# Four y buffers with a scatter semaphore each, index copies ahead of both indirect DMAs, and the low half of the weights subtracted in four operations

## The chip, the core and the metric

The kernel runs on one core of one Trainium2 chip. The metric is the time of one execution on the device, in microseconds (us). The core has TensorE (PE, matrix products), VectorE (DVE), ScalarE (ACT), GpSimd (POOL) and SyncE (SP, which here only issues DMAs). 16 DMA engines move the data of all queues.

## What is computed

Four batches of 512 rows of width 512. First an attention-like mask is made from `ctx_512` and added to x with its layer norm. Then comes a mixture of experts on 2,048 tokens, and the change lies in this part:

```python
x = x + xattn(ctx_512, layernorm(x), Wq, Wk, gamma_raw)
z = layernorm(x)
scores = sigmoid(z @ gate_w)                       # 16 experts
selected = top_k(scores + expert_bias, 2)          # 2 experts per token
w = scores[selected] / sum(scores[selected])
shared = silu(z @ shared_gate_w) * (z @ shared_up_w) @ shared_down_w
routed[token] += w * (silu(g) * u @ experts_down[e])   # g, u = split(z @ experts_gate_up[e])
out = x + shared + routed
```

## The kernel before

The 4,096 pairs of token and expert are sorted by expert and cut into tiles of 128 rows, each of one expert. An expert's last tile is filled up with dummy rows. With the given inputs there are 39 tiles. Ahead of them lie the attention part, the router and the shared expert, which write x plus the shared part to `out` by plain DMAs (`store_out`, L356). Then each tile goes through these steps:

- GpSimd copies the tile's token indices into `g_idx` (L465) and gathers its rows of z from HBM into `xg`, one of four buffers, with an indirect DMA (L468).
- TensorE transposes the rows into `ps_s` (L907); ScalarE copies them as `xh`, rounded to float32r (L690); VectorE subtracts and leaves the rest as `xl` (L1369).
- TensorE makes the up product with the expert's weights in three terms, high by high, high by low, low by high (L863 to L865); ScalarE applies silu (`sg`, L736), VectorE multiplies (`hb`, L1375); the result is transposed (L975), split again (`hh` L742, `hl` L1379) and goes through the down product into `ps_y`.
- ScalarE copies `ps_y` into `y2`, scaled by the row's weight (L749). `y2` has two buffers, and the copy waits until the scatter of the tile two before has landed.
- GpSimd copies the destination rows into `s_idx` (L474) and adds `y2` to `out` in HBM with an indirect DMA that accumulates (L483). An accumulating DMA reads its destination and writes it later, so two scatters in flight must not name the same row. Within an expert no token occurs twice, between experts it may.

A weight set of an expert is 128 x 3072 (gate and up, then down). It is loaded raw by SyncE into a ring of five, split into a high half by ScalarE (`split_high`, L665) and a low half by VectorE (`split_low`, L1272, one operation), three tiles ahead of its use.

Every engine runs its own queue in order, and they meet at semaphores. GpSimd's step t is: wait for the transposes of tile t, index copy and gather of tile t+4, index copy and scatter of tile t-4 (L519). The scatter of tile t waits at `y_st[1 - s]` for a count that VectorE made ahead of the loop, the table `before_i` (L1316 to L1318): 16 for each earlier scatter of the other parity that must have landed. Where tile t has another expert than tile t-1 this takes in scatter t-1; where it has the same, it is one scatter less. Tiles 0 to 2 use constants: tiles 1 and 2 wait for the scatter before them. After the loop, GpSimd scatters the last eight tiles without gathers (L535).

Of the kernel before, what the change touches and what calls it, by code (L numbers as in the profile page):

```python
# [24 lines left out]
P = 128  # L25
# [18 lines left out]
GATHERS = 4  # L44
WCOLS = KC * 2 * F + FC * H
# [45 lines left out]
def build(nc, x, ctx_in, wq_in, wk_in, gamma_in, gate_w_in, bias_in, sgate_in, sup_in, sdown_in, egu_in, edown_in, out):  # L91
    stack = ExitStack()
    with stack:
# [103 lines left out]
        before_f = sb("before_f", [1, 2, SLOT_TILES])  # L197
        before_i = sb("before_i", [1, SLOT_TILES], i32)
        evens = sb("evens", [1, SLOT_TILES + 1])


        def place(*sets):

            made = []
            for tensors in sets[:-1]:
# [24 lines left out]
             ("hl", [P, 2, F], f32r), ("y2", [P, 2, H], f32)])  # L230
# [62 lines left out]
        o_st, y_st = sem("o_st"), [sem(f"y_st{i}") for i in range(2)]  # L293
# [98 lines left out]
        def _(g):  # L392
# [23 lines left out]
            iota(evens[:], [[16, (SLOT_TILES + 1) // 2], [0, 2]])  # L416
# [46 lines left out]

            def gather(t, s):
                g.tensor_copy(g_idx[:, s:s + 1], tok_i[:, bass.ds(t, 1)]).then_inc(gi_rd, 1)  # L465
                g.wait_ge(gi_rd, t + 1)
                g.nop(nofuse=True)
                g.indirect_dma_start(out=xg[:, s, :], out_offset=None, in_=z_dram,  # L468
                                     in_offset=bass.IndirectOffsetOnAxis(ap=g_idx[:, s:s + 1], axis=0)).then_inc(g_ld[s], 16)

            def scatter(t, s4):

                s = s4 % 2
                g.tensor_copy(s_idx[:, s4:s4 + 1], row_i[:, bass.ds(t, 1)]).then_inc(si_rd, 1)  # L474
# [8 lines left out]
                g.indirect_dma_start(out=out, out_offset=bass.IndirectOffsetOnAxis(ap=s_idx[:, s4:s4 + 1], axis=0),  # L483
# [22 lines left out]
            g.wait_ge(tok_rd, 1)  # L506
            gather(0, 0)
# [11 lines left out]
            def step(t, s):  # L519
                g.wait_ge(e_tr, t + 1)  # L520
                gather(t + GATHERS, s % GATHERS)
                if isinstance(t, int) and t == 4:
                    g.wait_ge(o_st, 48)
                if not isinstance(t, int) or t >= 4:
                    scatter(t - 4, s % 4)

            first = FIRST + LAST
            for t in range(first):
                step(t, t)
            k = g.value_load(groups_i[0:1, 1:2], min_val=MIN_GROUPS - 1, max_val=GROUPS - 1)  # L530
            with g.Fori(0, GROUPS - 1) as u:
                with g.If(k - u > 0):
                    for t in range(first, first + GROUP):
                        step(GROUP * u + t, t)
            for t in range(first - 4, first + 4):  # L535
                scatter(GROUP * k + t, t % 4)
            for t in range(first + 2, first + 4):
                g.wait_ge(y_st[t % 2], 16 * (GROUP // 2) * k + 16 * (t // 2 + 1))  # L538
# [3 lines left out]
        def _(a):  # L542
# [201 lines left out]
            def copy_y(t, s, half):  # L744
# [11 lines left out]
            def step(t, s, half):  # L756
# [5 lines left out]
                if not isinstance(t, int) or t >= 3:  # L762
                    copy_y(t - 3, 1 - s, half)
            for t in range(FIRST):
                if t == 3:
                    a.wait_ge(wgt_rd, 1)
                step(t, t % 2, (t - 3) // 2)
            k = filled_groups(a)
            with a.Fori(0, GROUPS) as u:
                with a.If(k - u > 0):  # L770
                    for t in range(FIRST, FIRST + GROUP):
                        step(GROUP * u + t, t % 2, GROUP // 2 * u + (t - 3) // 2)
            tb = FIRST
            step(GROUP * k + tb, tb % 2, GROUP // 2 * k + (tb - 3) // 2)
# [3 lines left out]
            copy_y(GROUP * k + (tl - 3), (tl - 3) % 2, GROUP // 2 * k + (tl - 3) // 2)  # L778
            for t in (tb, tl):
                copy_h(GROUP * k + t, t % 2)  # L780
            for t in (tl - 2, tb, tl):
                copy_y(GROUP * k + t, t % 2, GROUP // 2 * k + t // 2)
# [3 lines left out]
        def _(pe):  # L786
# [3 lines left out]
            pe.wait_ge(consts, 14)  # L790
# [225 lines left out]
        def _(d):  # L1016
# [53 lines left out]
            d.wait_ge(consts, 14)  # L1070
# [196 lines left out]
            def split_low(e):  # L1267
# [4 lines left out]
                v.tensor_tensor(low, raw(e), high.bitcast(f32), ALU.subtract).then_inc(wl_rd, 1)  # L1272
# [160 lines left out]
```

## Time and profile before

| | us |
|---|---|
| median of 3 runs | 521.35 (518.06 to 522.28) |
| the profiled execution | 511.6 |
| its span, first to last instruction | 509.9 |
| mean granted TensorE clock in it | 0.884 |

The profile is of one execution, with times in us from the start of the span. A page lists busy time by engine, and the trace behind it answers queries: waits (who waited for whom), timelines (instructions of an engine in order of time, with the idle time before each and what ended it), windows (busy time of a stretch), DMAs (time from issue to landing). DMA_INDIRECT on POOL is the issue of a gather or scatter, that is the time in which GpSimd makes it; the data land later. In a timeline, a group in brackets is idle time and its releaser, which is inferred. The engines' busy shares over the span are PE 71%, DVE 59%, ACT 47%, POOL 50%.

### The profile page before, as it was taken

The numbers are of one execution on the slowest core, as the hardware profiler recorded it, in microseconds if no ns is written. First come the engines' busy times: TensorE is split into PE (matmuls) and PEld (weight loads), VectorE is DVE, ScalarE is ACT, GpSimd is POOL, SyncE is SP. The second block draws the span as 40 slices with busy tenths as digits, with TensorE's granted clock in tenths as the row PEclk, the third lists the DMA queues.
The fourth block names the chain that finished last, engine by engine and source line by source line (L and its number), as shares of the span: only waits on it lengthen the run. The fifth ranks groups of instructions, "written<-read, shape, count | busy, mean of one in ns | idle before, by whom it ended". The sixth has DMA issues, their size and how long they took to land. (4 is left out here: it accounts for less than half of the span.)

```text
span 509.9 us, 7845 instructions
## 1 busy us (share of the span) xinstructions
PE 362.4 (71%) x1592; PEld 254.2 (50%) x1593; DVE 300.1 (59%) x723; ACT 241.3 (47%) x469; POOL 254.5 (50%) x266
## 2 busy tenths in 40 slices
PE   3950006699918989965879999998888867787810
PEld 3310004454415566643568888776666655565600
DVE  1898988899997329997472332445628462444200
ACT  2686769275247465611423445538347432524310
POOL 2040007542435556744864565774768684575441
PEclk9995555799967999987899999999899998899975
DMA  8910000300002722101685887666769776744441
GB/s 249 381 43 0 0 0 2 145 23 0 0 0 83 252 100 103 63 2 28 199 292 130 189 213 167 165 126 162 191 141 255 236 214 198 185 78 67 62 63 21
DMA packets 31159, 61.52 MB, mean 121 GB/s; under 512 B 3040, under 2 KB 4320, under 8 KB 31136
## 3 DMA queue, kind: packets, MB, share of 16 engines
q1 hardware_dynamic: 22400, 40.81, 23.9%
q0 software_dynamic: 8736, 20.45, 20.4%
q8 instruction: 8, 0.13, 0.1%
q14 instruction: 15, 0.12, 0.1%
HBM read 42.38 MB, written 18.87 MB: 120 GB/s over the span
## 5 line engine op out<-in xcount | busy, mean ns | idle before, releaser
L483 POOL DMA_INDIRECT out<-y,s_idx x39 | 68.2, 1749 | 66.2 <-DMA out<-y,s_idx 40.0
L1369 DVE TENSOR_TENSOR xl<-ps_s,xh 128x512 fp32r<-128x512 f32 x39 | 26.9, 691 | 104.2 <-ACT xh L690 104.2
L863 PE MATMUL ps_gu<-w_high,xh 128*128 x156 | 67.0, 430 | 7.7 <-DVE xl L1369 4.8
L468 POOL DMA_INDIRECT xg<-z_dram,g_idx x39 | 56.3, 1445 | 31.0 <-POOL g_idx L465 23.1
L749 ACT ACTIVATE y<-ps_y,w_slot 128x512 f32<-128x512 f32 x39 | 26.8, 687 | 93.5 <-DMA out<-y,s_idx 80.9
L865 PE MATMUL ps_gu<-w_high,xl 128*128 x156 | 63.0, 404 | 0.0
L864 PE MATMUL ps_gu<-w_low,xh 128*128 x156 | 62.5, 401 | 0.0
L1272 DVE TENSOR_TENSOR w_low<-w_raw,w_high (+1 forms) x16 | 53.7, 3359 | 6.9 <-issue 6.8
L665 ACT ACTIVATE w_high<-w_raw (+1 forms) x16 | 44.5, 2779 | 8.6 <-DMA w_raw<-in_L_ffn_experts_down 6.2
L430 POOL TENSOR_TENSOR x_sb<-x_sb,sim x16 | 19.8, 1281 | 50.8 <-DVE sim L1204 50.8
L465 POOL COPY g_idx<-tok_i 128x1 int32 (+1 forms) x39 | 38.0, 976 | 12.9 <-DVE tok_i L1339 11.4
L863 PEld LDWEIGHTS ps_gu<-w_high,xh 128*128 128x128 f32 x156 | 30.3, 194 | 17.9 <-issue 12.8
L1082 DVE TENSOR_SCALAR_CACHE_REDUCE ctx_sb<-sim,cur 128x512 uint8<-128x512 f32 x56 | 38.1, 740 | 0.1
L863 PE MATMUL ps_y<-w_high,hh 128*128 x78 | 32.4, 416 | 6.9 <-issue 2.6
L826 PE MATMUL ps_s<-ident,sim 128*128 128x128 f32 x64 | 15.3, 419 | 26.5 <-DVE sim L1204 23.6
L444 POOL TENSOR_TENSOR hb<-sg,upc 128x256 f32<-128x256 f32 x16 | 14.7, 919 | 38.4 <-ACT upc L647 38.4
L865 PEld LDWEIGHTS ps_gu<-w_high,xl 128*128 128x128 f32 x156 | 30.4, 195 | 6.2
L864 PEld LDWEIGHTS ps_gu<-w_low,xh 128*128 128x128 f32 x156 | 30.6, 196 | 5.5
L897 PE MATMUL ps_y<-w_sh,hT 128*128 128x512 f32 x64 | 31.5, 619 | 0.0
L865 PE MATMUL ps_y<-w_high,hl 128*128 x78 | 30.6, 393 | 0.0
L864 PE MATMUL ps_y<-w_low,hh 128*128 x78 | 30.6, 392 | 0.0
L736 ACT ACTIVATE sg<-ps_gu 128x256 f32<-128x256 f32 x39 | 15.2, 390 | 30.2 <-PE ps_gu L865 30.2
(245 smaller groups left out, 816.2 us busy)
## 6 DMA issues: line engine op xcount, KB each, us to landing
w_raw<-in_L_ffn_experts_gate_up SPq DMA_DIRECT2D x16, 1024.0 KB, 6.0
w_raw<-in_L_ffn_experts_down SPq DMA_DIRECT2D x16, 512.0 KB, 6.3
x_sb<-in_x SPq DMA_DIRECT2D x4, 1024.0 KB, 9.1
z_dram<-z_sb SPq DMA_DIRECT2D x16, 256.0 KB, 2.1
out<-x_sb SPq DMA_DIRECT2D x2, 2048.0 KB, 10.8
xg<-z_dram,g_idx POOLq DMA_INDIRECT x39, 4.6
out<-y,s_idx POOLq DMA_INDIRECT x39, 5.0
w_sh<-in_L_ffn_shared_gate_w SPq DMA_DIRECT2D x1, 512.0 KB, 12.7
```

The source lines that it names most:

```text
L465: g.tensor_copy(g_idx[:, s:s + 1], tok_i[:, bass.ds(t, 1)]).then_inc(gi_rd, 1)
L468: g.indirect_dma_start(out=xg[:, s, :], out_offset=None, in_=z_dram, in_offset=bass.IndirectOffsetOnAxis(ap=g_idx[:, s:s + 1], axis=0)).th ...
L483: g.indirect_dma_start(out=out, out_offset=bass.IndirectOffsetOnAxis(ap=s_idx[:, s4:s4 + 1], axis=0), in_=y2[:, s, :], in_offset=None, com ...
L665: act(split(e)[0], raw(e), ACT.Copy).then_inc(wh_rd, 1)
L749: act(y2[:, s, :], ps_y[s][:], ACT.Copy, scale=w_slot[:, bass.ds(t, 1)]).then_inc(e_yev, 1)
L863: mm(bank, high[:, ks], w_of(w[0], k), start=(k == 0), stop=False)
L864: mm(bank, high[:, ks], w_of(w[1], k), start=False, stop=False)
L865: last = mm(bank, low[:, ks], w_of(w[0], k), start=False, stop=(k == n - 1))
L897: last = mm(ps_y[s][:], hT[:, s, k * P:(k + 1) * P], w_dn(w_sh[:, 0, :], k), start=(k == 0), stop=(k == FC - 1))
L1082: last = v.tensor_scalar(junk[:, j, :], sim[:, o + j, :], cur[:, 0, j:j + 1], 0.0, ALU.is_ge, ALU.add, accum_out=cnt[:, j:j + 1])
L1272: v.tensor_tensor(low, raw(e), high.bitcast(f32), ALU.subtract).then_inc(wl_rd, 1)
L1369: v.tensor_tensor(xl[:, s, :], ps_s[s][:], xh[:, s, :].bitcast(f32), ALU.subtract).then_inc(e_xl, 1)
```

## The change

- `y2` gets four buffers, and `y_st` four semaphores, one for each; ScalarE's copy of tile t waits for the scatter of tile t-4.
- A scatter waits at the three other semaphores. The table now has a flag: 1 where the expert changes, and 1 for every tile below 8. With the flag, all three scatters before must have landed; without it, each semaphore is asked for one landing less.
- In GpSimd's step both index copies come first, then the gather, then the scatter. The scatter's index copy waits that the scatter four tiles before has landed. The first four gather indices are copied ahead of the first gather.
- The low half of the weights is subtracted in four operations of 768 columns, and the last signals.

```diff
-        evens = sb("evens", [1, SLOT_TILES + 1])
+        waits = sb("waits", [1, SLOT_TILES + 1])
-             ("hl", [P, 2, F], f32r), ("y2", [P, 2, H], f32)])
+             ("hl", [P, 2, F], f32r), ("y2", [P, YS, H], f32)])
-        o_st, y_st = sem("o_st"), [sem(f"y_st{i}") for i in range(2)]
+        o_st, y_st = sem("o_st"), [sem(f"y_st{i}") for i in range(YS)]
-            iota(evens[:], [[16, (SLOT_TILES + 1) // 2], [0, 2]])
+            iota(waits_q[:, :, 0:YS - 1], [[16, (SLOT_TILES + 1) // YS], [0, YS - 1]], base=-16)
+            iota(waits_q[:, :, YS - 1:], [[16, (SLOT_TILES + 1) // YS], [0, 1]])
...
+            def gather_index(t, s):
+                g.tensor_copy(g_idx[:, s:s + 1], tok_i[:, bass.ds(t, 1)]).then_inc(gi_rd, 1)
             def gather(t, s):
-                g.tensor_copy(g_idx[:, s:s + 1], tok_i[:, bass.ds(t, 1)]).then_inc(gi_rd, 1)
                 g.wait_ge(gi_rd, t + 1)
                 g.nop(nofuse=True)
...
-            def scatter(t, s4):
-                s = s4 % 2
-                g.tensor_copy(s_idx[:, s4:s4 + 1], row_i[:, bass.ds(t, 1)]).then_inc(si_rd, 1)
+            def scatter_index(t, s, quads):
+                if not isinstance(quads, int) or quads >= 1:
+                    g.wait_ge(y_st[s], 16 * quads)
+                g.tensor_copy(s_idx[:, s:s + 1], row_i[:, bass.ds(t, 1)]).then_inc(si_rd, 1)
+            def scatter(t, s):
                 g.wait_ge(e_yev, t + 2)
-                if isinstance(t, int) and 1 <= t < 3:
-                    g.wait_ge(y_st[1 - s], 16)
-                elif not isinstance(t, int) or t >= 3:
-                    landed = g.value_load(before_i[0:1, bass.ds(t, 1)], min_val=16, max_val=16 * SLOT_TILES)
-                    g.wait_ge(y_st[1 - s], landed)
+                if isinstance(t, int):
+                    for j in range(1, min(t, YS - 1) + 1):
+                        g.wait_ge(y_st[(s - j) % YS], 16 * ((t - j) // YS + 1))
+                else:
+                    least = g.value_load(before_i[0:1, bass.ds(t, 1)], min_val=16, max_val=16 * SLOT_TILES)
+                    for j in range(1, YS):
+                        g.wait_ge(y_st[(s - j) % YS], least if j > s or s == YS - 1 else least + 16)
                 g.wait_ge(si_rd, t + 1)
...
+            for t in range(GATHERS):
+                gather_index(t, t)
             gather(0, 0)
...
                 g.wait_ge(e_tr, t + 1)
+                gather_index(t + GATHERS, s % GATHERS)
+                scatters = not isinstance(t, int) or t >= 4
+                if scatters:
+                    scatter_index(t - 4, s % YS, quads)
                 gather(t + GATHERS, s % GATHERS)
...
-                if not isinstance(t, int) or t >= 4:
-                    scatter(t - 4, s % 4)
+                if scatters:
+                    scatter(t - 4, s % YS)
...
-                if not isinstance(t, int) or t >= 2:
-                    a.wait_ge(y_st[s], 16 * half)
-                act(y2[:, s, :], ps_y[s][:], ACT.Copy, scale=w_slot[:, bass.ds(t, 1)]).then_inc(e_yev, 1)
+                if not isinstance(quads, int) or quads >= 1:
+                    a.wait_ge(y_st[s4], 16 * quads)
+                act(y2[:, s4, :], ps_y[s][:], ACT.Copy, scale=w_slot[:, bass.ds(t, 1)]).then_inc(e_yev, 1)
...
-                v.tensor_tensor(low, raw(e), high.bitcast(f32), ALU.subtract).then_inc(wl_rd, 1)
+                for c in range(LOW_PARTS):
+                    cs = slice(c * WCOLS // LOW_PARTS, (c + 1) * WCOLS // LOW_PARTS)
+                    last = v.tensor_tensor(low[:, cs], raw(e)[:, cs], high[:, cs].bitcast(f32), ALU.subtract)
+                last.then_inc(wl_rd, 1)
...
-            st.link(v.scalar_tensor_tensor(before_f[:, 1, 1:], before_f[:, 0, 1:], 16.0, evens[:, 0:SLOT_TILES - 1], ALU.mult, ALU.add))
-            st.mark(v.tensor_copy(before_i[:, 1:], before_f[:, 1, 1:]))
+            st.link(v.scalar_tensor_tensor(before_f[:, 1, 1:], iota_s[0:1, 1:], 2.0 * YS, before_f[:, 0, 1:], ALU.is_lt, ALU.max))
+            st.link(v.scalar_tensor_tensor(before_f[:, 2, 1:], before_f[:, 1, 1:], 16.0, waits[:, 1:SLOT_TILES], ALU.mult, ALU.add))
+            st.mark(v.tensor_copy(before_i[:, 1:], before_f[:, 2, 1:]))
```

Here YS is 4 and LOW_PARTS is 4.

## Rows read from the trace of the kernel before

**Rows 1.** The page: span of the profiled execution.

```profile
span 509.9 us, 7845 instructions
```

**Rows 2.** Waits, 255 to 500 us: us in total, times, longest.

```profile
ACT y L749 <- DMA out<-y,s_idx: 80.9, 22, 7.1
POOL out L483 <- DMA out<-y,s_idx: 40.0, 16, 5.9
```

**Rows 3.** Timeline of ScalarE: start, us, instruction; the silu of tiles 7, 11, 38.

```profile
288.05 0.39 ACT L736 ACTIVATE sg<-ps_gu 128x256 f32<-128x256 f32 x1 [1.86 <-PE ps_gu L865]
...
307.17 0.39 ACT L736 ACTIVATE sg<-ps_gu 128x256 f32<-128x256 f32 x1 [1.86 <-PE ps_gu L865]
...
478.10 0.39 ACT L736 ACTIVATE sg<-ps_gu 128x256 f32<-128x256 f32 x1 [0.32 <-PE ps_gu L865]
```

**Rows 4.** Timeline of GpSimd: a step from scatter 4 to scatter 5.

```profile
292.73 1.60 POOL L483 DMA_INDIRECT out<-y,s_idx  x1 [0.80 <-DMA out<-y,s_idx]
293.77 0.77 POOL L465 COPY g_idx<-tok_i 128x1 int32 x1
295.32 1.01 POOL L468 DMA_INDIRECT xg<-z_dram,g_idx  x1 [0.79 <-ACT y L749]
296.33 0.20 POOL L474 COPY s_idx<-row_i 128x1 int32 x1
297.34 1.60 POOL L483 DMA_INDIRECT out<-y,s_idx  x1 [0.80 <-DMA out<-y,s_idx]
```

**Rows 5.** Timeline of GpSimd: scatters 0, 1 and 2.

```profile
271.74 1.64 POOL L483 DMA_INDIRECT out<-y,s_idx  x1 [0.83 <-POOL s_idx L474]
...
277.36 1.60 POOL L483 DMA_INDIRECT out<-y,s_idx  x1 [1.74 <-DMA out<-y,s_idx]
...
283.51 1.59 POOL L483 DMA_INDIRECT out<-y,s_idx  x1 [2.35 <-DMA out<-y,s_idx]
```

**Rows 6.** Timeline of GpSimd: scatters 36, 37 and 38, the last.

```profile
488.19 1.57 POOL L483 DMA_INDIRECT out<-y,s_idx  x1 [0.75 <-issue]
...
492.64 1.57 POOL L483 DMA_INDIRECT out<-y,s_idx  x1 [2.69 <-DMA out<-y,s_idx]
...
498.31 1.57 POOL L483 DMA_INDIRECT out<-y,s_idx  x1 [3.89 <-DMA out<-y,s_idx]
```

**Rows 7.** Timeline of GpSimd: an index copy, scatters 9 and 10, a gather, scatter 32.

```profile
238.45 0.66 POOL L465 COPY g_idx<-tok_i 128x1 int32<-128x1 int32 x1
...
317.88 1.60 POOL L483 DMA_INDIRECT out<-y,s_idx  x1 [2.09 <-issue]
...
325.02 1.61 POOL L483 DMA_INDIRECT out<-y,s_idx  x1 [0.80 <-issue]
...
357.50 3.94 POOL L468 DMA_INDIRECT xg<-z_dram,g_idx  x1 [0.79 <-POOL g_idx L465]
...
468.81 4.55 POOL L483 DMA_INDIRECT out<-y,s_idx  x1 [0.76 <-issue]
```

**Rows 8.** Timeline of VectorE: three queued operations; one subtraction of the weights.

```profile
237.28 2.77 DVE L1349 TENSOR_TENSOR slot_a<-slot_a,wk_part 128x752 bf16<-128x752 bf16 x3
...
357.19 3.36 DVE L1272 TENSOR_TENSOR w_low<-w_raw,w_high  x1 [0.50 <-issue]
```

**Rows 9.** All scatters by tile: time from issue to landing.

```profile
DMA to landing us min/median/max: 4.5/5.0/8.9
```

**Rows 10.** DMA view at scatter 20: times, us to landing.

```profile
out<-y,s_idx POOLq DMA_INDIRECT x1, 6.8
```

**Rows 11.** Timeline of GpSimd: scatters 20 and 21.

```profile
384.53 1.61 POOL L483 DMA_INDIRECT out<-y,s_idx  x1 [0.80 <-POOL s_idx L474]
...
393.64 1.60 POOL L483 DMA_INDIRECT out<-y,s_idx  x1 [0.80 <-POOL s_idx L474]
```

**Rows 12.** Windows: us, busy by engine (instructions), clock, DMA share, GB/s.

```profile
280.00:300.00 20.00, 20.00 (x104) 16.76 (x103) 5.79 (x12) 8.17 (x18) 12.06 (x17) 1.00 0.79 185
...
360.00:420.00 60.00, 48.45 (x214) 36.41 (x213) 31.22 (x34) 28.91 (x41) 42.87 (x38) 0.97 0.75 205
```

More of the change, by code:

```diff
@@ L44 @@
 GATHERS = 4
+YS = 4
+LOW_PARTS = 4
+assert GROUP == YS
 WCOLS = KC * 2 * F + FC * H
@@ L415, in _ @@
             iota(dump[:], [[0, 1]], base=B * N, mult=1)
-            iota(evens[:], [[16, (SLOT_TILES + 1) // 2], [0, 2]])
+            waits_q = waits[:].rearrange("o (q s) -> o q s", s=YS)
+            iota(waits_q[:, :, 0:YS - 1], [[16, (SLOT_TILES + 1) // YS], [0, YS - 1]], base=-16)
+            iota(waits_q[:, :, YS - 1:], [[16, (SLOT_TILES + 1) // YS], [0, 1]])
             def first_layernorm(h):
@@ L517, in _, with step @@
             g.wait_ge(tab_rd, 4)
-            def step(t, s):
+            def step(t, s, quads):
                 g.wait_ge(e_tr, t + 1)
+                gather_index(t + GATHERS, s % GATHERS)
+                scatters = not isinstance(t, int) or t >= 4
+                if scatters:
+                    scatter_index(t - 4, s % YS, quads)
                 gather(t + GATHERS, s % GATHERS)
@@ L533, in _ @@
                     for t in range(first, first + GROUP):
-                        step(GROUP * u + t, t)
+                        step(GROUP * u + t, t, u + (t - 4) // YS)
             for t in range(first - 4, first + 4):
-                scatter(GROUP * k + t, t % 4)
-            for t in range(first + 2, first + 4):
-                g.wait_ge(y_st[t % 2], 16 * (GROUP // 2) * k + 16 * (t // 2 + 1))
+                scatter_index(GROUP * k + t, t % YS, k + t // YS)
+                scatter(GROUP * k + t, t % YS)
+            for t in range(first, first + YS):
+                g.wait_ge(y_st[t % YS], 16 * k + 16 * (t // YS + 1))
         @block.scalar
@@ L754, in split_next, with step @@
                     split_high(e)
-            def step(t, s, half):
+            def step(t, s4, quads):
+                s = s4 % 2
                 copy_x(t + 1, 1 - s)
@@ L762, in step @@
                 if not isinstance(t, int) or t >= 3:
-                    copy_y(t - 3, 1 - s, half)
+                    copy_y(t - 3, (s4 - 3) % YS, quads)
             for t in range(FIRST):
@@ L766, in _ @@
                     a.wait_ge(wgt_rd, 1)
-                step(t, t % 2, (t - 3) // 2)
+                step(t, t, (t - 3) // YS)
             k = filled_groups(a)
@@ L771, in _ @@
                     for t in range(FIRST, FIRST + GROUP):
-                        step(GROUP * u + t, t % 2, GROUP // 2 * u + (t - 3) // 2)
+                        step(GROUP * u + t, t, u + (t - 3) // YS)
             tb = FIRST
-            step(GROUP * k + tb, tb % 2, GROUP // 2 * k + (tb - 3) // 2)
+            step(GROUP * k + tb, tb, k + (tb - 3) // YS)
             tl = FIRST + 1
@@ L789, in _ @@
             mm(ps_m[:, 0:P], wq[:], wk[:], start=True, stop=True).then_inc(m_mm, 1)
-            pe.wait_ge(consts, 14)
+            pe.wait_ge(consts, 15)
             pe.wait_ge(ctx_ld, 16)
```

15 lines of the change are left out of this document (8 added, 7 removed).

## The prediction

> **What bounds the kernel now.** The span is 509.9 us and the profiled run 511.6 us [rows 1], so 1.7 us lie around the span. The change touches only the expert stage, from the first scatter at 271.74 us to the end. The view of waits was read first. ScalarE's copies into y wait 80.9 us for scatters to land and GpSimd's scatters 40.0 us [rows 2]. The larger figure invites the wrong reading, so the timelines came next, engine by engine.
>
> TensorE first. ScalarE's silu runs once per tile, behind the tile's up product. Over four tiles from 288.05 us it comes every 4.78 us [rows 3], at a granted clock of 1.00, the upper of the two levels (2.4 GHz) [rows 12]. From tile 11 (307.17 us) to tile 38 (478.10 us) the 27 steps take 6.33 us each, 1.55 us more [rows 3]. So TensorE paces only the first tiles; later something slower does.
>
> GpSimd next. A step without any wait is 292.73 to 297.34 us, 4.61 us [rows 4]: scatter 1.60, index copy 0.20 (the row's 0.77 overlaps the scatter's last 0.57), gap 0.79, gather 1.01, index copy 0.20, gap 0.81. Both gaps are a copy's semaphore and the next DMA's dispatch. The 39 scatters start from 271.74 to 498.31 us [rows 5, 6], 38 intervals of 226.6 us in sum, followed only by a landing and the kernel's end. That is the chain that sets the time. ScalarE's 80.9 us are its shadow: y's copy waits because the scatter two tiles back left GpSimd late. If that wait vanished alone, the scatters would not start earlier, with one exception (below).
>
> What lengthens the intervals beyond 4.61 us is of two kinds.
>
> (1) VectorE's `w_low` subtraction keeps GpSimd out. It runs from 357.19 for 3.36 us, to 360.55. The gather that started at 357.50 takes 3.94 us instead of 1.01 and ends 0.89 us behind it [rows 7, 8]. Index copies and scatters meet the same (scatter 32 took 4.55 us instead of 1.57) [rows 6, 7]. Eight intervals that wait for no landing are long for this reason alone: tile 10's 7.14 us [rows 7] and those of tiles 13, 16, 17, 24, 25 and 29, up to 7.54, against 4.61, and tile 33's, in the tail, 5.50 against 2.55. Their excess is 2.53+2.84+2.93+2.51+2.91+2.61+2.64+2.95 = 21.9 us.
>
> (2) A scatter whose expert differs from the scatter's before waits until that one has landed. The inputs' routing, worked out from the reference, gives the experts 6,3,6,3,3,1,1,3,1,1,2,1,3,1,3,1 tiles: 15 such boundaries. Tiles 1 and 2 wait too, by constants; they took 5.62 and 6.15 us [rows 5], tile 38 at the end 5.67 [rows 6]: about 5.0 us of landing [rows 9] and 0.7 to 0.8 of dispatch.
>
> **The change part by part**, against this chain.
>
> A. *The subtraction in four pieces, intervals without boundary.* A piece is 3.36/4 = 0.84 us, so an operation of GpSimd that arrives within one waits at most 0.84, on average 0.42. Can it get in between pieces? Three VectorE operations of two SBUF inputs ran back to back from 237.28 to 240.05 us, and GpSimd's index copy, begun at 238.45, ended at 239.11, in their midst [rows 7, 8]. I take yes. Within 3.4 us about three GpSimd operations can meet pieces: 3 x 0.42 = 1.3 us. Bounds: one half piece (0.4), or all of it as now (2.7). Eight intervals: -21.9 + 8 x 1.3 = -11.5 us (-18.7 to 0).
>
> The Trainium skill (SBUF — State Buffer, Who interferes with whom) speaks against this for the DMAs: it infers that a tensor_tensor takes only the shared read interface, while descriptor generation needs the write interface, so the one should not stall the other. This trace disagrees: 3.94 us against 1.01, ending with the subtraction. By the page the stalls of tiles 13, 16, 17, 22, 24, 28 and 33, whose blocked operation was a DMA, would have another cause and stay, and the sum below would be about -5 us.
>
> B. *The same at boundaries.* Tile 21 took 9.11 us where scatter 20 landed after 6.8 [rows 10, 11]. Three intervals are of this pattern; the others are tile 22 (7.74, landing 5.9) and tile 28 (7.53, landing 5.1). The floor is landing + 0.8: -1.5 - 1.0 - 1.6 = -4.2 us before rounding (0 if A fails).
>
> C. *Index copies in front.* Scatter, copy, copy, what is left of the first gap (0.79 - 0.20), gather, scatter: 1.60+0.20+0.20+0.60+1.01 = 3.6 us, plus a gap of 0 to 0.8 between two DMAs issued back to back, which no row shows. I take the middle: 4.0, or 0.6 saved (0 to 1.0). Intervals that neither wait for a landing nor lie in the tail: tiles 8, 10 to 14, 16, 17, 19, 20, 24, 25, 29, thirteen: -7.8 us (-13 to 0). The tail has no gathers and gains nothing. The scatter's index copy has a new wait, for the scatter four tiles before; the gather is queued behind it, and TensorE's transposes wait for that. But that scatter was issued 3 x 4.0 us earlier at least and lands within 8.9 [rows 9]: nothing.
>
> D. *Four buffers.* One interval of the 38 is long with neither a stall nor a landing of its neighbour to wait for: tile 37's 4.45 us [rows 6], set by y's buffer, where 2.55 would do: -1.9 us. Elsewhere they give ScalarE and TensorE about two more tiles of lead, which ends in nothing while GpSimd paces. But they are cover: the lead grows by 2 x 4.78 = 9.6 us, so GpSimd's delays in E reach TensorE later or not at all.
>
> E. *The first eight in series.* The new table sets its flag for every tile below 8. Tiles 3, 4, 5 and 7, now 4.62 us, then wait for the landing before them; taken at 5.75, by tile 1's 5.62, tile 2's 6.15 and tile 38's 5.67: 4 x 1.13 = +4.5 us (+3 to +6). No copy or split hides it, since it lies in the chain itself.
>
> F. *More to wait for.* Three waits where one was, and additions to registers: about 0.1 us at 21 landings, +2 us (0 to 4). Landings: a scatter now directly follows a gather in the queue, and expert loads lie in a shorter time. Landings range from 4.5 to 8.9 us with a median of 5.0 [rows 9]. At the ten boundaries from tile 15 to 31 I add 0.3 us: +3 (0 to 10).
>
> At nothing: the copies of four gather indices before gather 0, and the longer table on VectorE (one linked operation), since ScalarE and VectorE wait for the shared expert there, not for gathers; the second iota, in the first microseconds. VectorE's three more starts per expert delay `xl`: the three operations of 752 columns took 2.77 us, 0.92 each [rows 8], against 0.84 for a piece of 768, so about 0.1 us per start. TensorE's lead covers it; if that cover were gone, thirteen splits by 0.3 us would cost 4 us.
>
> Sum: -11.5 - 4.2 - 7.8 - 1.9 + 4.5 + 2 + 3 = -15.9 us. Span 494.0, run 495.7 us, 0.969 of 511.6. The runs' median is 521.35 us, 1.9% above the profiled run; at the same ratio the changed kernel has 505 us. Check against TensorE: 27 steps of 4.78 us from tile 11 put tile 38's silu near 436 us; the new chain reaches scatter 38 at 498.3 - 15.9 = 482 us, so it still has the later end.
>
> **The rivals.**
>
> *The pieces don't let GpSimd in.* VectorE takes the four without yielding. For it: they are queued back to back. Against: the copy that ended in the midst of three queued operations [rows 7, 8]; it is one. A and B vanish: about 0 us, 521 us, no change.
>
> *TensorE's pace.* ScalarE's 80.9 us were the bound after all, and four buffers bring 4.78 us per tile to the end: 478.1 - 436.2 = 42 us less, 0.918 of the run, 479 us. Against: the boundaries keep their landings, 21 intervals of at least 4.5 + 0.8 us.
>
> *Slower: landings get longer.* Mechanism: scatter, gather and expert load share the DMA engines, busy 0.75 of 360 to 420 us [rows 12]; when more is in flight, a scatter's last row comes later, and 21 intervals of the chain (seven at the start, fourteen boundaries behind them) wait for exactly that. For it: 8.9 against 4.5 us is this effect. Against: the first intervals and the tail have few or no loads beside them. With the 3 us that the sum has for it already, it makes the kernel slower by 1% (5 us) from (15.9 + 3 + 5)/21 = 1.1 us more per landing; at 1.4 us the run is 21 x 1.4 - 18.9 = 10 us slower than before, 532 us. The Trainium skill (DMA: Bandwidth & Descriptors, SWDGE vs HWDGE vs iDMA) says why: inside each DMA engine GpSimd's queue and the other queues take turns. The range of landings here agrees.
>
> **How the numbers follow.** Forecast 0.66; pieces that don't let in 0.15; TensorE's pace 0.05; longer landings 0.14. The likeliest gives 505 us. Its own range runs from -11.5 to -18.7 in A, -7.8 to -13 in C and 5 to 0 in F, together -33 us, to -7 with F at 14: 487 to 514 us. For 8 in 10, the range runs from 489 (leaving out TensorE's pace and a little) to 522 (holding the second rival, leaving out most of the third). A measurement of this kernel tells about 1% from no change. Faster 0.70, within it 0.16, slower 0.14.
>
> **What would show it.** Right: four `w_low` of about 0.85 us per expert; no GpSimd copy or DMA in the expert stage above 2.5 us; intervals of about 4.0 us without boundary and landing + 0.8 at boundaries; tiles 3 to 7 in series; ScalarE's wait for landings nearly gone or moved to where GpSimd lags by four tiles; last scatter near 482 us. Wrong: GpSimd operations still of 3 to 4 us; a gap of 0.8 us between gather and scatter; a median landing above 6 us; or intervals with GpSimd idle for y's copy, which would make TensorE or the loads the bound.

## The result and the profile after

| | us |
|---|---|
| changed kernel, median of 5 runs | 492.93 (489.13 to 495.33) |
| kernel before, 5 runs beside them | 518.06 (510.88 to 522.28) |
| ratio, with its 95% interval | 0.9548 [0.9506, 0.959] |
| profiled execution, and its span | 489.13, 487.4 (before 511.6, 509.9) |
| mean granted clock in it | 0.884 (before 0.884) |

The change makes the kernel faster by 4.5%. The forecast was 3.1% (505 us, range 489 to 522): the direction and the range hold, and the gain is about half as large again as forecast. The mean granted clock of the two profiled executions is the same, so the difference between them lies in the schedule. The profiled execution of the kernel before is one of its shortest, 6.5 us below the median beside it, and the changed kernel's 3.8 us below, so differences between profiles come out smaller than those between medians.

The page of the changed kernel, part 1 (span) and part 5 (line, engine, operation, count | busy us, mean ns | idle before, releaser):

```profile
span 487.4 us, 8007 instructions
...
L496 POOL DMA_INDIRECT out<-y,s_idx x39 | 63.7, 1632 | 80.2 <-DMA out<-y,s_idx 67.7
...
L1297 DVE TENSOR_TENSOR w_low<-w_raw,w_high (+1 forms) x64 | 57.0, 953 | 9.5 <-issue 9.5
...
L475 POOL DMA_INDIRECT xg<-z_dram,g_idx x39 | 45.7, 1171 | 21.2 <-issue 13.5
```

Its waits from 255 to 490 us (us in total, times, longest) answer to [rows 2]:

```profile
POOL out L496 <- DMA out<-y,s_idx: 67.7, 29, 6.1
...
ACT w_high L686 <- DMA w_raw<-in_L_ffn_experts_down: 12.8, 5, 6.4
...
ACT y L771 <- DMA out<-y,s_idx: 1.8, 1, 1.8
```

ScalarE's wait for landings has gone from 80.9 to 1.8 us, GpSimd's has risen from 40.0 to 67.7. The wait did not vanish, it moved to the engine that sets the order. All pieces of the subtraction take about the same time, by the view of the tile `w_low` (count: ns min/median/max, first and last start in us):

```profile
L1297 DVE TENSOR_TENSOR w_low<-w_raw,w_high x64: 945/951/1004, 233.6 to 447.6; - x52, 128x768 fp32r<-128x768 f32 x12
```

All scatters by tile, issue to landing, against [rows 9]:

```profile
DMA to landing us min/median/max: 4.7/5.3/8.4
```

The timeline of GpSimd (start, us, instruction, idle time before it and its releaser) at the first scatter and the last two, against [rows 5, 6]:

```profile
268.25 1.63 POOL L496 DMA_INDIRECT out<-y,s_idx  x1 [4.37 <-DMA out<-x_sb]
...
470.22 1.57 POOL L496 DMA_INDIRECT out<-y,s_idx  x1 [0.88 <-DMA out<-y,s_idx]
471.22 0.76 POOL L481 COPY s_idx<-row_i 128x1 int32 x1
475.88 1.56 POOL L496 DMA_INDIRECT out<-y,s_idx  x1 [3.89 <-DMA out<-y,s_idx]
```

The last scatter starts 22.43 us earlier (498.31 to 475.88). Of this 18.94 us lie in the 38 intervals (226.57 to 207.63) and 3.49 us ahead of the first scatter, where the prediction had put nothing.

Two steps of the changed kernel on GpSimd, one that meets no subtraction (322.77 to 327.30, 4.53 us, beside [rows 4]) and one that does (356.45 to 361.25, 4.80 us; such steps took 7 us and more):

```profile
322.77 1.59 POOL L496 DMA_INDIRECT out<-y,s_idx  x1 [2.16 <-DMA out<-y,s_idx]
323.79 0.78 POOL L470 COPY g_idx<-tok_i 128x1 int32 x1
323.92 0.77 POOL L481 COPY s_idx<-row_i 128x1 int32 x1
325.35 1.00 POOL L475 DMA_INDIRECT xg<-z_dram,g_idx  x1 [0.67 <-issue]
327.30 1.60 POOL L496 DMA_INDIRECT out<-y,s_idx  x1 [0.95 <-DMA out<-y,s_idx]
...
356.45 1.60 POOL L496 DMA_INDIRECT out<-y,s_idx  x1 [0.30 <-issue]
357.47 0.89 POOL L470 COPY g_idx<-tok_i 128x1 int32 x1
358.32 0.91 POOL L481 COPY s_idx<-row_i 128x1 int32 x1
359.38 1.56 POOL L475 DMA_INDIRECT xg<-z_dram,g_idx  x1 [0.15 <-issue]
361.25 1.60 POOL L496 DMA_INDIRECT out<-y,s_idx  x1 [0.30 <-issue]
```

And VectorE's timeline there:

```profile
357.36 3.56 DVE L1297 TENSOR_TENSOR w_low<-w_raw,w_high  x4 [1.14 <-issue]
```

The four pieces take about 0.95 us each, each starting shortly before the one ahead of it ends; they end at 358.32, 359.19, 360.06 and 360.92. The copies end at 358.36 and 359.23, each 0.04 us behind the end of a piece, and the gather, issued in the third piece, ends 0.88 us behind that piece and takes 1.56 us, where one long subtraction made it 3.94 [rows 7]. So GpSimd gets in at each boundary between pieces. The second thing to see are the gaps. In the free step they are 0.67 and 0.95 us, in the stalled one 0.15 and 0.30: with both copies in front, what fills the gaps goes on while the engine is held up, and the stall costs only what exceeds them (0.27 us in this pair of steps).

### The profile page after: what moved, and what is told of

Its sections match the earlier page's. It is cut to its first block, busy times and chain, and to the rows that moved or that the text cites. A ratio compares the mean times of both kernels' runs of the same rounds, so it can differ in the third digit from the quotient of the medians.

```text
span 487.4 us, 8007 instructions
## 1 busy us (share of the span) xinstructions
PE 355.1 (73%) x1592; PEld 252.2 (52%) x1593; DVE 304.4 (62%) x772; ACT 242.1 (50%) x469; POOL 227.6 (47%) x267
## 4 chain that ended last, share of the span: by engine, by line
DVE 30%; PE 30%; DMA 18%; issue 9%; ACT 6%; POOL 3%; POOLq 1%; SPq 1%; DVEq 1%; ACTq 0%
DMA out<-y,s_idx 16%; DVE ctx_sb L1105 5%; PE ps_gu L886 4%; PE ps_gu L888 4%; PE ps_gu L887 4%; PE ps_s L835 3%; PE ps_y L886 2%; DVE ctx_sb L1191 2%; DVE gT L1182 2%; PE ps_s L930 2%; DVE m L1187 2%; PE ps_y L888 2%; PE ps_y L887 2%; ACT ctxT L634 1%; DVE w_low L1297 1%
## 5 line engine op out<-in xcount | busy, mean ns | idle before, releaser
L496 POOL DMA_INDIRECT out<-y,s_idx x39 | 63.7, 1632 | 80.2 <-DMA out<-y,s_idx 67.7
L1297 DVE TENSOR_TENSOR w_low<-w_raw,w_high (+1 forms) x64 | 57.0, 953 | 9.5 <-issue 9.5
L475 POOL DMA_INDIRECT xg<-z_dram,g_idx x39 | 45.7, 1171 | 21.2 <-issue 13.5
L470 POOL COPY g_idx<-tok_i 128x1 int32 (+1 forms) x39 | 28.5, 736 | 16.6 <-DVE tok_i L1366 11.7
L1402 DVE TENSOR_TENSOR hb<-ps_gu,sg 128x256 f32<-128x256 f32 x39 | 16.3, 419 | 30.9 <-ACT sg L757 30.9
L481 POOL COPY s_idx<-row_i 128x1 int32 (+1 forms) x39 | 31.9, 818 | 0.0
```

Source lines behind the costliest of these rows:

```text
L481: g.tensor_copy(s_idx[:, s:s + 1], row_i[:, bass.ds(t, 1)]).then_inc(si_rd, 1)
L1297: last = v.tensor_tensor(low[:, cs], raw(e)[:, cs], high[:, cs].bitcast(f32), ALU.subtract)
```

## The experiments

The sums below group the 38 intervals between starts of scatters (us, each from 39 rows of GpSimd's timeline of one profiled execution). "Stalled" are the eight of step A, "free" tiles 8, 11, 12, 14, 19, 20, "series" tiles 3, 4, 5, 7, "tail" 32, 36, 37, and "landing" the seventeen others, that is the 15 boundaries and tiles 1 and 2.

| kernel | first scatter | stalled | free | series | landing | tail | last scatter |
|---|---|---|---|---|---|---|---|
| before | 271.74 | 56.74 | 27.77 | 18.49 | 114.04 | 9.53 | 498.31 |
| changed | 268.25 | 34.16 | 27.29 | 23.40 | 114.83 | 7.95 | 475.88 |
| changed, again | 269.23 | 35.17 | 27.38 | 22.73 | 118.61 | 7.96 | 481.08 |
| e1, pieces alone | 271.17 | 43.67 | 28.12 | 18.48 | 116.80 | 9.60 | 487.84 |
| e2, one piece | 270.56 | 38.01 | 31.09 | 23.74 | 123.56 | 7.95 | 494.91 |
| e9, two pieces | 267.49 | 38.48 | 28.06 | 24.21 | 110.22 | 7.96 | 476.42 |
| e3, copies back | 268.69 | 38.75 | 29.94 | 23.08 | 109.14 | 7.98 | 477.58 |
| e4, load early | 269.30 | 40.72 | 23.46 | 24.08 | 113.90 | 8.25 | 479.71 |
| e5, no series | 269.88 | 40.14 | 28.43 | 18.56 | 116.21 | 7.95 | 481.17 |
| e11, both | 267.64 | 44.44 | 27.77 | 17.15 | 107.22 | 8.20 | 472.42 |
| e10, first copies alone | 271.19 | 53.50 | 27.83 | 18.45 | 120.83 | 9.73 | 501.53 |

The landings differ from one execution to the next: the changed kernel's two profiles are 3.8 us apart in that column, and e10, whose steps in this stage are those of the kernel before, stands 6.8 us above it there and 3.2 below it in the stalled column. Only larger differences are read from these sums.

**The pieces alone** (e1). The kernel before, with

```diff
-                v.tensor_tensor(low, raw(e), high.bitcast(f32), ALU.subtract).then_inc(wl_rd, 1)
+                for c in range(LOW_PARTS):
+                    cs = slice(c * WCOLS // LOW_PARTS, (c + 1) * WCOLS // LOW_PARTS)
+                    last = v.tensor_tensor(low[:, cs], raw(e)[:, cs], high[:, cs].bitcast(f32), ALU.subtract)
+                last.then_inc(wl_rd, 1)
```

> The kernel before with the subtraction of the low half in four operations of 768 columns, and nothing else of the change. Theory 1 (GpSimd's chain of scatters sets the time, and VectorE's long operation was its main loss): the eight intervals that were 2.5 to 3 us too long go back to 4.6 us or a little above (-18 to -22 us), the stage starts 3 to 4 us earlier since gather 0 is no longer held ahead of GpSimd's last shared gate; no series at the start, no four buffers. Ratio to before 0.950 to 0.960, as fast as the changed kernel or 1 to 4 us faster. ScalarE's wait for landings stays large (above 40 us), since y keeps two buffers. Theory 2 (ScalarE's wait for y's buffers was the bound): the split brings little without the buffers, 0.985 to 1.00.

Measured: 500.65 us (498.15 to 503.74), ratio 0.9614 [0.9517, 0.971]: some 8 us behind the changed kernel, where the first theory had it level or ahead, and the first scatter comes 0.57 us earlier, not 3 to 4. The eight stalled intervals fall by 13.07 us, where step A had 11.5, and nearly all of this is in seven of them: they fall from 51.24 to 38.20 us, and seven free steps of 4.61 make 32.27, so 5.93/7 = 0.85 us of a stall are left (the working had 1.3). The eighth, tile 33, hardly falls (5.50 to 5.47 us), although scatter 32 now takes 2.15 us and not 4.55. The timelines of ScalarE and GpSimd show why:

```profile
461.64 0.69 ACT L750 ACTIVATE y<-ps_y,w_slot 128x512 f32<-128x512 f32 x1 [4.95 <-DMA out<-y,s_idx]
```

```profile
463.75 1.57 POOL L484 DMA_INDIRECT out<-y,s_idx  x1 [2.99 <-DMA out<-y,s_idx]
```

The copy of y for tile 33 waits until scatter 31, issued at 455.73, has landed (5.7 us later), as y has two buffers here. In the kernel before the stall covered this wait. The free step stays at 4.61. ScalarE still waits 55.2 us for landings with most of the gain there, so most of that wait is a shadow, as read, but not at tile 33. By the medians the pieces alone bring 18 us of the change's 25, by the profiled executions 10.5 of 22.4.

**The change with the subtraction in one piece** (e2).

```diff
-LOW_PARTS = 4
+LOW_PARTS = 1
```

> The changed kernel with the subtraction in one operation again; four buffers, the copies in front and the series at the start stay. Theory 1: the eight long intervals come back (+20 us), the earlier start goes (+3.5), the series at the start (+8) stays: 1.00 to 1.02 of before, 515 to 528 us. Theory 2: the four buffers keep most of the gain, 0.955 to 0.975.

Measured: 508.28 us (507.63 to 509.66), ratio 0.9764 [0.9677, 0.9851]. The rest of the change brings 2.4% by itself (1.5 to 3.2), more than the first theory's nothing and about what the second had. With the 3.9% of the pieces alone that is more than the 4.5% of both together, though by little more than the intervals allow. The four buffers alone were not run. The stalls are back: all scatters by line,

```profile
L496 POOL DMA_INDIRECT out<-y,s_idx x39: 1561/1595/4582, 270.6 to 494.9; - x39
```

has a longest of 4.58 us, where the changed kernel's is 2.14. They only meet other tiles: the eight fall to 38.0, but tiles 9, 15 and 21 rise to 10.39, 9.90 and 10.23 us (6.26, 6.76 and 6.27 in the changed kernel), and with them the free and landing columns together by 12.5 us against the changed kernel's first profile and 8.7 against its second. Sums over fixed tiles are therefore to be read together.

**Two pieces** (e9).

```diff
-LOW_PARTS = 4
+LOW_PARTS = 2
```

> The changed kernel with two operations of 1536 columns in place of four of 768: a piece is then about 1.7 us. In one piece (3.36 us) the eight intervals without a boundary that met the subtraction (tiles 10, 13, 16, 17, 24, 25, 29, 33) took 38.0 us, in four pieces 34.2 to 35.2. Theory 1, the queue runs ahead while the GpSimd engine is held up, so a hold-up of less than the two gaps of a step (about 1.5 us) is absorbed: pieces of 1.7 us cost at most a few tenths per meeting, the eight take 35 to 36 us, no GpSimd operation is above 3.0 us, and the time is that of the changed kernel, 491 to 498 us (ratio 0.95 to 0.965). Theory 2, the loss goes in proportion to the length of a piece: the eight lie midway, at 36.5 us or more, and the run at 498 to 503 us.

Measured: 493.62 us (489.46 to 497.41), ratio 0.9603 [0.9418, 0.9788]. Both theories miss a part. The eight take 38.48 us, as the second had it, and the longest scatter 3.13, above the first's bound of 3.0. The timelines of GpSimd and of VectorE show it:

```profile
359.01 3.13 POOL L496 DMA_INDIRECT out<-y,s_idx  x1 [0.94 <-DMA out<-y,s_idx]
```

```profile
357.24 3.43 DVE L1297 TENSOR_TENSOR w_low<-w_raw,w_high  x2 [0.91 <-issue]
```

The scatter is issued just behind the start of the second piece (358.92 us, for 1.75 us) and ends 1.47 us behind that piece, so it waits nearly the whole of it. Yet the time, and the chain of 208.93 us, are those of four pieces within what two profiles differ. The runs of one piece (from 507.63 us) and of two (up to 497.41) do not touch, while those of two and four pieces cover each other; the intervals of the ratios, from different chips, are too wide to say more.

**The index copies back to their places** (e3). The changed kernel, with the scatter's index copy behind the gather again:

```diff
                 gather_index(t + GATHERS, s % GATHERS)
-                scatters = ...
-                if scatters:
-                    scatter_index(t - 4, s % YS, quads)
                 gather(t + GATHERS, s % GATHERS)
...
                 if scatters:
+                    scatter_index(t - 4, s % YS, quads)
                     scatter(t - 4, s % YS)
```

> The changed kernel with each index copy right in front of its own DMA again, in GpSimd's steps (the four copies ahead of gather 0 stay). The prediction's step C (two semaphore gaps in a row cost 0.6 us per step): thirteen intervals longer by 0.4 to 0.6 us, 5 to 8 us slower than the changed kernel, 0.965 to 0.970 of before. Theory 3 (GpSimd's instruction queue needs about 2.0 us from a gather's start to the next scatter's start, whatever the copy does, as 295.32 to 297.34 us before and 325.35 to 327.30 us after): within 1.5 us of the changed kernel, 0.951 to 0.958.

Measured: 499.2 us (490.79 to 502.49), ratio 0.9606 [0.9505, 0.9706]. A free step is 4.72 us against 4.53; stalled steps are about 5.6 (tile 16 5.61, tile 17 5.62, tile 24 5.71) against 4.3 to 4.8 (4.30, 4.80, 4.69). So the copies in front save 0.2 us in a free step and 0.8 to 1.3 in a stalled one (0.5 to 1.1 against the repeat), 6 to 7 us over the two columns. A stalled step of GpSimd here:

```profile
358.12 0.90 POOL L470 COPY g_idx<-tok_i 128x1 int32 x1
359.81 1.78 POOL L475 DMA_INDIRECT xg<-z_dram,g_idx  x1 [0.80 <-POOL g_idx L470]
...
362.71 1.60 POOL L496 DMA_INDIRECT out<-y,s_idx  x1 [0.92 <-PE ps_s L929]
```

Both gaps keep their length, 0.80 and 0.92 us, as each DMA stands right behind its own copy: they shrink only with the copies in front. In the total this is not resolved: the intervals overlap, and the profiled execution, at 490.79 us the lowest of the four, has landings 5.7 us shorter than the changed kernel's.

**The table's value loaded ahead of the gather** (e4).

```diff
                 if scatters:
                     scatter_index(t - 4, s % YS, quads)
+                    least = landings(t - 4)      # g.value_load(before_i[0:1, bass.ds(t, 1)], ...)
                 gather(t + GATHERS, s % GATHERS)
...
-                    scatter(t - 4, s % YS)
+                    scatter(t - 4, s % YS, least)
```

> The changed kernel with the load of the table's value moved ahead of the gather, so that between gather and scatter only the waits are left. Theory 3: what fills the 0.95 us between the gather's end and the scatter's start is the instruction queue with this load in it; the gap falls to 0.3 to 0.5 us in the intervals that wait for no landing, which then take 4.0 us, and the kernel is 4 to 8 us faster than the changed one, 0.940 to 0.948 of before. Rival: the gap is the dispatch of a DMA behind a DMA; nothing changes, 0.953 to 0.958.

Measured: 493.51 us (492.81 to 494.4), ratio 0.9481 [0.9397, 0.9565]. GpSimd's timeline:

```profile
322.50 1.60 POOL L500 DMA_INDIRECT out<-y,s_idx  x1 [0.80 <-DMA out<-y,s_idx]
323.53 0.77 POOL L470 COPY g_idx<-tok_i 128x1 int32 x1
323.66 0.76 POOL L481 COPY s_idx<-row_i 128x1 int32 x1
325.09 1.01 POOL L475 DMA_INDIRECT xg<-z_dram,g_idx  x1 [0.67 <-POOL s_idx L481]
326.40 1.60 POOL L500 DMA_INDIRECT out<-y,s_idx  x1 [0.30 <-issue]
```

The gap between gather and scatter is 0.30 us in place of 0.95, and the step 3.90. So 0.65 us of the gap were the load of a table value into a register between the two DMAs. The six free intervals fall from 27.3 to 23.5, but ScalarE now waits 15.6 us for loads of weights (13.4 in the repeat of the changed kernel), tile 25 takes 11.28 us, and the time is that of the change within the intervals: of the 4 to 8 us that the theory had, none is seen.

**The changed kernel again, without the series, and with the gate first** (e0, e5, e6). e5 takes the first steps out of the loop, where tiles 3 to 6 wait only if the table's flag is set, and the table has its flag without the rule for the first eight; e6 puts the gate of the last tile of the shared expert ahead of the first gathers.

```diff
-            st.link(v.scalar_tensor_tensor(before_f[:, 1, 1:], iota_s[0:1, 1:], 2.0 * YS, before_f[:, 0, 1:], ALU.is_lt, ALU.max))
+            st.link(v.scalar_tensor_tensor(before_f[:, 1, 1:], iota_s[0:1, 1:], 3.0, before_f[:, 0, 1:], ALU.is_lt, ALU.max))
...
+                    other = g.value_load(before_i[0:1, t:t + 1], min_val=0, max_val=16)
+                    with g.If(other > 0):
+                        all_before()
```

```diff
             gate(T - 2, 0)
+            gate(T - 1, 1)
...
             gather(1, 1)
-            gate(T - 1, 1)
```

> The changed kernel unaltered, as the reference for the three that run beside it on the same chip. 0.951 to 0.959 of before.

> The changed kernel with the flag for the first tiles taken from the experts alone: the scatters of tiles 3 to 6 are peeled out of the loop and wait only where the expert changes (at tile 6 here). Theory 1: the intervals of tiles 3, 4, 5 and 7 fall from 5.6 to 6.1 us to about 4.5, and all that follows is 4 to 6 us earlier: 0.940 to 0.950 of before. Rival: further on the stage waits for something else, the loads of the experts' weights (ScalarE waits 12.8 us for them in the changed kernel); then the gain of the first tiles is given back between tiles 20 and 30, and the time is within 2 us of the changed kernel.

> The changed kernel with the shared expert's last gate on GpSimd moved ahead of the copies and the first gathers. Theory 1: the 3.5 us by which the changed kernel's expert stage starts earlier come from this gate, which stands behind gathers 0 and 1 (before: ready near 234 us, run at 240.93; changed: ready near 232, run at 237.15). With it in front the gate runs near 232.5 us and the stage starts 3 to 5 us earlier again; 0.942 to 0.950 of before. Rival: the start hangs on something else (clock, gathers): no change against the changed kernel.

Measured: again 493.96 us (492.97 to 500.03), 0.9559 [0.9464, 0.9653]; without the series 492.0 (489.54 to 494.33), 0.9476 [0.9401, 0.955]; gate first 495.45 (493.73 to 500.48), 0.9575 [0.9484, 0.9666]. Without the series the four intervals are 18.56 us again, 4.2 less than in the repeat, but the stalled ones take 5.0 us more and the last scatter stands at 481.17 against 481.08. ScalarE's wait for loads is 16.7 us. In these two profiles what the series costs is paid where it stands and given back later; the medians are 2 us apart, with intervals that overlap. The gate first brings nothing: that step of the shared expert starts 5.4 us earlier, but GpSimd's last four adds start at 242.24 us against the repeat's 242.57, since the copies then fall on the pieces, and ScalarE waits 8.62 us for these adds.

**Both edits together** (e8, with the gate first too, and e11, without).

> The changed kernel with the table's value loaded ahead of the gather, no series at the first tiles, and the last shared gate in front. If the three add up on GpSimd's chain: 4 + 5 + 4 us off the changed kernel, 0.925 to 0.935 of before, and faster than both kernels. If the loads of the weights are what comes next: between 0.935 and 0.948, with ScalarE waiting over 20 us for loads and the scatters' intervals long between tiles 21 and 30.

> The changed kernel with two edits together: the table's value is loaded ahead of the gather instead of between gather and scatter, and tiles 3 to 7 use the table's own flag (a wait only where the expert changes) instead of running in series. Alone the first gave 0.948 and the second 0.948 beside 0.955 for the change. With the order of the gate moved as well the time was 487.3 us (0.9385 [0.931, 0.946]); moving the gate alone had given nothing. Theory 1, the gate's place is worth nothing here too: 485 to 490 us, ratio 0.936 to 0.946, first scatter at 269 to 270 us, tiles 3, 4, 5 and 7 at 17 to 18.6 us in sum. Theory 2, the gate's place gave part of it: 491 us or more. In both ScalarE is expected to wait over 12 us in sum for the loads of expert weights, in place of the waits of GpSimd that are gone: the chain of scatters does not get shorter than about 204 us, since the loads come next.

Measured: e8 487.33 us (484.78 to 490.07), 0.9385 [0.9314, 0.9456]; e11 484.96 (484.27 to 485.65), 0.9406 [0.9259, 0.9553]. Both medians lie below the changed kernel's, e8's interval touches that of the change (0.9506) not at all, and the gate's place is worth nothing, as the first theory of e11 had it. ScalarE waits 15.9 us for loads in e8, not over 20. Waits of e11 from 255 to 490 us, and the engines' shares of the chain that ended last:

```profile
POOL out L508 <- DMA out<-y,s_idx: 32.4, 14, 3.9
...
POOL out L508 <- ACT y L784: 25.5, 10, 7.0
ACT w_high L699 <- DMA w_raw<-in_L_ffn_experts_down: 18.5, 7, 8.5
```

```profile
PE 44%; DVE 30%; issue 9%; ACT 6%; DMA 5%; POOL 2%; SPq 1%; DVEq 0%; POOLq 0%; ACTq 0%
```

In the changed kernel that chain had

```profile
DVE 30%; PE 30%; DMA 18%; issue 9%; ACT 6%; POOL 3%; POOLq 1%; SPq 1%; DVEq 1%; ACTq 0%
```

GpSimd now waits 25.5 us for y itself, nearly as long as for landings, so TensorE and the loads of weights take part in the bound. That they are why this kernel is the shortest is not shown: the shares of the chain change from profile to profile (the repeat of the changed kernel has DMA 35% and PE 14%), and e5 has PE 45% and DMA 4% at 494.33 us. Whether a deeper ring of weights would move the bound was not tried.

**The first four gather indices alone** (e10). The kernel before, with

```diff
+            for t in range(GATHERS):
+                gather_index(t, t)
             gather(0, 0)
             gather(1, 1)
             gate(T - 1, 1)
```

> The kernel before, with one thing of the change: the first four gather indices are copied ahead of gather 0; nothing else. Theory 1, these copies no longer stand between the gathers with a semaphore wait each, so GpSimd's four last adds of x and the shared part begin some 3.5 us earlier, ScalarE's last copies that wait for those adds follow, and the first scatter starts 2.5 to 3.5 us earlier: at 268 to 269.5 us (before: 271.7), with the rest of the chain of scatters as before, 224 to 229 us; the run is 2 to 4 us shorter, ratio about 0.994. Theory 2, the earlier first scatter of the changed kernel has another cause (a load that arrives earlier, or one profile's scatter): it stays at 271 to 272 us and the ratio is 1.00. The time alone hardly tells these apart; the position of the first scatter and of the four adds does.

Measured: 516.14 us (508.05 to 518.29), ratio 0.9934 [0.9844, 1.0025]; first scatter at 271.19. The rows of both engines that matter stand in the next section. The time can't tell the two theories apart, the positions can, and give each a part: the four adds begin 2.4 us earlier, near what the first expected, and the first scatter only 0.55, where the second had it.

## Why the prediction came out as it did

**A, the pieces: right, and its size close, but tile 33 misread.** Alone they took 13.0 us from seven of the eight intervals (e1), where the working had 9.9 for these seven (18.97 - 7 x 1.3). Tile 33 was not long "for this reason alone": behind its stall stood a wait for y's buffer, which the pieces do not touch, and its interval is 4.59 us or more in every profile with two buffers, 3.57 or less in every one with four (2.64 in the changed kernel). The guess that GpSimd gets in between queued operations stood on a single copy; in the changed kernel no scatter is above 2.14 us and no gather above 1.79. The rival that the pieces don't let in falls. On the rule of the Trainium skill (SBUF — State Buffer, Who interferes with whom), by which a tensor_tensor would not stall the DMAs and the sum would be about -5 us: the runs disagree for these indirect DMAs, since cutting this operation, and nothing else, took the longest scatter down with it (4.58 us with one piece, 3.13 with two, 2.14 with four).

**C, the copies in front: the mechanism wrong, and the term mis-sized in both directions.** The prediction put the gain into every step: "0.6 saved" by a gap of 0.4 us between the DMAs. The gap is 0.95 us, what the prediction itself had named as a sign of being wrong. The six free intervals lost 0.5 us in sum, not 3.6. It took the gap between two DMAs for one of dispatch, while 0.65 of it is the load of the table's value, which stands there in the code; with the load moved the step is 3.90 us, close to the 4.0 forecast (e4). Part of what the copies save is also lost again: with the copies back a free step takes 4.72 us (e3) against 4.61 with the pieces alone (e1), and what it has more in its code are waits, above all for three scatters instead of one, which F had priced at landings alone. On the other side the eight stalled intervals fell by 22.6 us, where A and C together had 15.7 (11.5 and seven times 0.6). Of these 6.9 us more, 3.2 are A's in the seven intervals and 1.2 tile 33's; the other 2.5 are C's: beside e1 the seven fall by another 6.7 us (5.7 in the repeat), 0.95 a step, where the working had 0.6. With the copies in front, both gaps of a step can run while the engine is held up, so that a short stall costs nearly nothing; A and C were added as if independent, and they are not. The 6.9 us more and the 3.1 us less leave 3.8 us in the change's favour: two misses of opposite sign, which is luck.

**The start: missed, priced at nothing.** The prediction said that the change touches only what follows the first scatter, and that copying four indices ahead costs nothing "since ScalarE and VectorE wait for the shared expert there, not for gathers". The first scatter starts 3.49 us earlier (2.51 in the repeat), and 0.42 of these lie ahead of all that changed: GpSimd's first index copy starts at 233.62 us before, at 233.20 in the changed kernel and at 234.39 in its repeat. Timelines of GpSimd, ScalarE, VectorE, TensorE and SyncE before:

```profile
234.77 3.66 POOL L468 DMA_INDIRECT xg<-z_dram,g_idx  x1 [0.96 <-POOL g_idx L465]
...
240.93 0.73 POOL L444 TENSOR_TENSOR hb<-sg,upc 128x256 f32<-128x256 f32 x1
...
245.56 4.94 POOL L448 TENSOR_TENSOR x_sb<-x_sb,ysb 128x512 f32<-128x512 f32 x4
...
246.93 0.60 ACT L659 ACTIVATE ysb<-ps_y 128x512 f32<-128x512 f32 x1 [4.10 <-POOL x_sb L448]
...
249.38 0.69 DVE L1369 TENSOR_TENSOR xl<-ps_s,xh 128x512 fp32r<-128x512 f32 x1 [9.33 <-ACT xh L690]
249.98 3.16 DVE L1349 TENSOR_TENSOR slot_a<-slot_a,wk_part 128x752 bf16<-128x752 bf16 x3
...
253.24 2.23 PE L942 MATMUL ps_m<-slot_a,gT 128*128 128x141 bf16 x32
...
256.47 0.47 SPq L359 DMA_DIRECT2D out<-x_sb  x1
...
270.73 0.18 POOL L474 COPY s_idx<-row_i 128x1 int32<-128x1 int32 x1 [3.04 <-DMA out<-x_sb]
```

The same of the changed kernel:

```profile
234.34 1.28 POOL L475 DMA_INDIRECT xg<-z_dram,g_idx  x1 [0.60 <-POOL g_idx L470]
...
237.15 0.74 POOL L449 TENSOR_TENSOR hb<-sg,upc 128x256 f32<-128x256 f32 x1
...
241.38 4.94 POOL L453 TENSOR_TENSOR x_sb<-x_sb,ysb 128x512 f32<-128x512 f32 x4
...
252.28 0.47 SPq L362 DMA_DIRECT2D out<-x_sb  x1
```

And of e10, with the copies alone:

```profile
234.87 3.67 POOL L470 DMA_INDIRECT xg<-z_dram,g_idx  x1 [0.61 <-POOL g_idx L465]
...
240.04 0.73 POOL L444 TENSOR_TENSOR hb<-sg,upc 128x256 f32<-128x256 f32 x1
...
243.18 3.73 POOL L448 TENSOR_TENSOR x_sb<-x_sb,ysb 128x512 f32<-128x512 f32 x3
247.62 1.27 POOL L448 TENSOR_TENSOR x_sb<-x_sb,ysb 128x512 f32<-128x512 f32 x1 [0.71 <-ACT ysb L664]
```

Read backwards: scatter 0 waits for the store of x plus the shared part into `out`. The store stands in SyncE's queue behind a weight load, which waits for TensorE's `ps_m` (to 255.47); that needs VectorE's `slot_a`, queued behind `xl`, which waits for ScalarE's `xh`, which stands behind the `ysb` copies, and these wait for GpSimd's four adds, behind the gathers. From the start of the adds to the issue of the store it is 10.91 us before, 10.90 in the changed kernel, 10.95 in its repeat. So the adds, 4.18 us earlier, bring the store 4.19 forward; it then took 15.1 us to land in place of 14.2. From the first index copy to the adds it is 11.94 us before, 8.18 in the changed kernel and in its repeat, 9.45 in e10 and 11.03 in e1: of the 3.76 us saved, the copies alone give 2.49 and the pieces alone 0.91. The copies alone (e10) bring the adds 2.38 us forward but `hb` only 0.89, as the whole subtraction still holds gather 0 for 3.67 us; the last add then waits for ScalarE, and the store gains 1.20. The pieces alone (e1) bring the store 0.88 us and the first scatter 0.57. Neither moves the first scatter much, both together do, and with two pieces too (267.49). Moving the gate (e6) does not, because the adds still stand behind the gathers.

**B and F, boundaries and landings: the pattern right, the split off.** Tile 22 took 7.98 us behind a landing of 7.1, tile 28 9.21 behind 8.4: landing + 0.8, as forecast. But the three intervals fell by 0.9 us, not 4.2, as these landings were longer than before (5.9 and 5.1), while eleven other boundaries fell by 1.5 us and tiles 1, 2 and 6 rose by 3.2. In sum the column stands 0.8 us higher, as B and F had it; with 3.8 us between two profiles of one kernel that agreement is luck, and no proof of either. The median landing rose from 5.0 to 5.3 us, far from the 1.4 us at which the slower rival decides.

**D and E: right where they stand.** The tail lost 1.58 us (1.9 forecast), all in tile 37; but tile 37 was not the only interval that y's buffers set, as tile 33 shows. Tiles 3, 4, 5 and 7 cost 4.91 us more, 4.24 in the repeat (4.5 forecast). What that costs the whole is open: taking the series away returned 4.2 us there and nothing at the last scatter of e5's profile, while on top of the early load the median goes from 493.51 (e4) to 484.96 us (e11, on another chip).

**TensorE.** Tile 38's silu stood at 456.13 us, 20 us ahead of its scatter, so the rival of TensorE's pace was not reached by the change; with e11 it begins to be.

**The sum.** In terms of the profiled run the forecast was -15.9 us and the measurement -22.4: 3.5 from the start, 3.8 from A and C (with tile 33's buffer), less 0.7 in D and E together. The predicted time is 12.1 us above the median; 3.2 of these because the kernel before was 518.06 us beside it, not 521.35 (times 0.969).

## What to carry to other kernels

Cut a long VectorE operation where GpSimd's work stands on the path, and look for the first size at which the stalls fit into gaps that can run meanwhile; here four pieces were not measurably faster than two. Before pricing a step at nothing because "nobody waits for it", follow what stands behind it on its engine to the end, through the other engines' queues, even into a store that a later stage waits for. Two cures for the same stall are not added, and of a gap between two instructions ask first what the code puts into it.

## What the hardware showed that was not expected

- While GpSimd was held up by VectorE, what fills the gaps ahead of its next DMAs went on: with the index copies in front, the gap ahead of a gather fell from 0.67 to 0.15 us and that between gather and scatter from 0.95 to 0.30; with a copy right ahead of each DMA they stayed at 0.80 and 0.92 (e3).
- The load of one table value into a register between two indirect DMAs took 0.65 us (0.95 to 0.30 us when it was moved).
- Four queued operations of 768 columns took 3.56 us and two of 1536 took 3.43, where one of 3072 took 3.36: each further start costs about 0.07 us here.
